# Closing, projection, norm and rotation between the last two attentions in one block, norm by pairs of tiles on GpSimd and VectorE

**Profiler page.** One profiled execution on the slowest core, in us unless ns is written; L12 is line 12 of the kernel. 1 busy time (PEld: TensorE's weight loads), 2 busy tenths in 40 slices (PEclk: granted clock), 3 DMA queues, 4 the chain that ended last, 5 costly groups with the idle time before them and its releaser, 6 DMA issues. The chain is left out here.

```text
span 4088.3 us, 84716 instructions
## 1 busy us (share of the span) xinstructions
PE 3628.5 (89%) x32526; PEld 2735.4 (67%) x32526; DVE 2350.7 (57%) x5487; ACT 1946.6 (48%) x3116; POOL 983.4 (24%) x1701
## 2 busy tenths in 40 slices
PE   5789998998979998898897999889899799888998
PEld 3468666776657766676665786567676577656776
DVE  6554586655436458665543645856544355585656
ACT  5952356344664336534566432653456642364421
POOL 4502132313210213221321021422232001242212
PEclk7999999998989999999998999999999899999999
DMA  5620000101212000100221200010021120001012
GB/s 186 238 83 32 6 2 4 52 1 55 82 40 85 24 1 2 53 3 1 71 68 48 93 6 1 2 55 1 1 94 50 42 93 6 1 2 45 2 58 95
DMA packets 59505, 182.55 MB, mean 45 GB/s; under 512 B 8534, under 2 KB 10328, under 8 KB 54520
## 3 DMA queue, kind: packets, MB, share of 16 engines
q1 hardware_dynamic: 59128, 177.43, 12.1%
HBM read 148.44 MB, written 28.97 MB: 43 GB/s over the span
## 5 line engine op out<-in xcount | busy, mean ns | idle before, releaser
L788 DVE TENSOR_REDUCE a_MX<-a_S 128x1 f32<-128x512 f32 (+2 forms) x864 | 445.5, 552 | 68.1 <-PE a_S L599 55.6
L732 ACT ACTIVATE a_P<-a_S 128x1024 f32<-128x1024 f32 (+1 forms) x360 | 333.1, 939 | 290.4 <-PE a_S L572 289.9
L1332 ACT ACTIVATE next_a_P<-next_bank 128x1024 f32<-128x1024 f32 (+1 forms) x240 | 225.3, 939 | 238.9 <-PE next_bank L1260 197.9
L595 PE MATMUL a_S<-a_KT,a_QT 96*128 96x512 bf16 (+2 forms) x864 | 284.8, 332 | 42.3 <-DVE a_MX L788 39.7
L572 PE MATMUL a_S<-a_QT,a_KT 99*128 99x128 bf16 (+6 forms) x1680 | 283.2, 276 | 3.8 <-ACT a_P L732 2.6
L2728 POOL TENSOR_TENSOR h_hl<-h_g,h_hh 128x512 fp32r<-128x512 f32 (+1 forms) x102 | 131.1, 1286 | 451.9 <-DVE h_hh L133 451.9
L1339 ACT ACTIVATE next_a_P<-next_a_P 128x1024 f32<-128x1024 f32 (+1 forms) x240 | 231.4, 966 | 0.0
L635 PE MATMUL a_O<-a_P,a_Vh 128*32 128x128 f32 (+1 forms) x5184 | 224.6, 276 | 4.4 <-POOL a_P L336 3.0
L336 POOL TENSOR_SCALAR_AFFINE_SELECT a_P<-a_P 128x128 f32<-128x128 f32 (+2 forms) x360 | 126.3, 363 | 365.2 <-ACT a_P L732 342.8
L1284 PE MATMUL next_bank<-next_a_P,next_a_Vh 128*32 128x128 f32 x3456 | 150.8, 290 | 55.6 <-ACT next_a_P L1339 39.4
L635 PEld LDWEIGHTS a_O<-a_P,a_Vh 128*32 128x32 f32 (+1 forms) x5184 | 182.0, 118 | 24.2 <-issue 11.4
(11 more groups left out here) (1155 smaller groups left out, 10389.7 us busy)
## 6 DMA issues: line engine op xcount, KB each, us to landing
h_shares<-gates SPq DMA_DIRECT2D x48, 256.0 KB, 4.4
f3uph<-cut_wup_h SPq DMA_DIRECT2D x12, 768.0 KB, 6.3
f3upl<-cut_wup_l SPq DMA_DIRECT2D x12, 768.0 KB, 7.7
f_w0f<-tern_w0f SPq DMA_DIRECT2D x6, 1024.0 KB, 6.2
f3dnh<-cut_wdn_h SPq DMA_DIRECT2D x15, 384.0 KB, 3.3
f3dnl<-cut_wdn_l SPq DMA_DIRECT2D x15, 384.0 KB, 3.9
X<-in_x SPq DMA_DIRECT2D x8, 512.0 KB, 3.6
out_tokens<-X SPq DMA_DIRECT2D x8, 512.0 KB, 2.6
```

The costliest lines, as they stand in the source:

```text
L595: last = nc.tensor.matmul(dst, QT[0:ROWS, u, 0, qb * P:(qb + 1) * P], KT[0:ROWS, u if kper else 0, 0, a * P:e * P], start=True, stop=(e <= ...
L732: nc.scalar.activation(Pb[(u * NS + s) % NPB][:, 0:w], src[:, 0:w], ACT.Exp, scale=50.0 if cap else scale).then_inc(exp_done, 1)
L788: nc.vector.tensor_reduce(MX[:, qb, (a // 4):(a // 4) + 1], S1[(u * NC + ci) % 2][:, 0:(e - a) * P], AX.X, ALU.max).then_inc(mx_taken, 1)
L1332: nc.scalar.activation(self.Pb[g % self.NPB][:, 0:w], self.Sp[g % 2][:, 0:w], ACT.Tanh, scale=0.25 / 50.0).then_inc(self.tanh_done, 1)
```

**Starting point.**

| | before |
|---|---|
| median of 3 runs (lowest to highest) | 4086.45 us (4086.44 to 4089.6) |
| the profiled execution: its own time / its span | 4090.05 us / 4088.3 us |
| granted TensorE clock, mean | 0.969 |
| busy PE / VectorE / ScalarE / GpSimd | 89% / 57% / 48% / 24% |
| busy in 2707 to 2729 us: PE, VectorE, ScalarE, GpSimd | 18.84, 10.06, 12.92, 0.93 of 22 us |
| busy in 2729 to 2742 us | 9.97, 0.43, 6.80, 0.00 of 13 us |
| busy in 2742 to 2765 us | 19.74, 15.32, 2.86, 15.87 of 23 us |

**Computes.**

```python
def _L2_ffn_ref(x, Wa, Wp, w_std, w_rec):
    ...
    y = out.transpose(0, 2, 1, 3).reshape(Bx, Tx, C)
    return y @ Wp

def _L3_attn_ref(x, q_proj, k_proj, v_proj, o_proj, q_norm, k_norm):
    ...
    def rmsnorm(x, w):
        var = jnp.mean(jnp.square(x), axis=-1, keepdims=True)
        return x * jax.lax.rsqrt(var + EPS) * w

    def apply_rope(x):
        ...
        x1, x2 = (x[..., :half], x[..., half:])
        return jnp.concatenate([x1 * cos - x2 * sin, x1 * sin + x2 * cos], axis=-1)
    ...
    k = rmsnorm(x @ k_proj.T, k_norm)
    q = rmsnorm((x @ q_proj.T).reshape(B, L, H, HD), q_norm)
    v = x @ v_proj.T
    ...
    q = apply_rope(q)
    k = apply_rope(k)
    ...
x = _layernorm(x + _L2_ffn_ref(x, L2_ffn_Wa, L2_ffn_Wp, L2_ffn_w_std, L2_ffn_w_rec), axis=-1)
x = _layernorm(x + _L3_attn_ref(x, L3_attn_q_proj, L3_attn_k_proj, L3_attn_v_proj, L3_attn_o_proj, L3_attn_q_norm, L3_attn_k_norm), axis=-1)
```

**Modification.** A new class `Follow` holds the projection and the norm; `close_layer` takes it as `follow` and calls its steps for each tile, in the programs of its own block. TensorE projects tile t as soon as its turned parts are written, four tiles behind the product of the closing; ScalarE takes it out one tile later. The norm goes by pairs of tiles: GpSimd rotates and normalises the pairs 0 and 1, VectorE the pairs 2 and 3, and VectorE sums the squares of all four. The projection takes two of the eight PSUM banks, so that the banks of products and of turned tiles are 2 and 2 instead of 3 and 3. The closing moves out of the `Core` of the attention before it into that of the one behind it, the loads that stood with the projection move along, and both attentions write `Y0`. Of the products into spare banks 12 are left, behind the last projection.

```diff
--- before.py
+++ after.py
-def norm_rope(nc, core, name, QK, SQ, nh, D, cosw, sinw, eps_in, PT):
...
+class Follow:
+    def __init__(self, nc, c, core, name, XT, W, parts, W_loaded=None, norm=None):
+        S = lambda n: core.sem(f"{name}_{n}")
+        self.nc, self.XT, self.W, self.parts, self.W_loaded, self.norm = nc, XT, W, parts, W_loaded, norm
+        self.projected, self.moved = S("projected"), S("moved")
+        if norm:
+            self.QK, self.nh, self.D, self.cosw, self.sinw = norm
+            shape = [P, NT, self.nh * self.D]
+            self.SQ = c.enter_context(sbuf(nc, name + "_sq", shape, F32))
+            self.RT = c.enter_context(sbuf(nc, name + "_rot", shape, F32))
+            self.R = c.enter_context(sbuf(nc, name + "_rms", [P, NT, self.nh], F32))
+            self.summed, self.rooted, self.inverted = S("summed"), S("rooted"), S("inverted")
+            self.v_link, self.p_link = S("v"), S("p")
+    def place(self, c, name, n):
+        self.banks = [c.enter_context(psum(self.nc, f"{name}_f{i}", [P, CH], F32)) for i in range(n)]
+    def project(self, pe, t, taken):
+        if t == 0 and self.W_loaded:
+            pe.wait_ge(*self.W_loaded)
+        pe.wait_ge(taken, t + 1)
+        for j, (a, e, pieces) in enumerate(self.parts):
+            n = t * len(self.parts) + j
+            if n >= len(self.banks):
+                pe.wait_ge(self.moved, n - len(self.banks) + 1)
+            mms = [m for k in range(KC) for m in pairs([x[:, k, t * P:(t + 1) * P] for x in self.XT],
+                                                       [w[:, k, a:e] for w in self.W])]
+            for i, (x, w) in enumerate(mms):
+                last = self.nc.tensor.matmul(self.banks[n % len(self.banks)][:, 0:e - a], x, w, start=(i == 0),
+                                             stop=(i == len(mms) - 1))
+            last.then_inc(self.projected, 1)
+    def move(self, act, t):
+        nc = self.nc
+        for j, (a, e, pieces) in enumerate(self.parts):
+            n = t * len(self.parts) + j
+            act.wait_ge(self.projected, n + 1)
+            src = self.banks[n % len(self.banks)]
+            if self.norm:
+                nc.scalar.activation(self.SQ[:, t, :], src[:, 0:self.nh * self.D], ACT.Square)
+            for u, v, f in pieces:
+                last = nc.scalar.activation(f(t), src[:, u:v], ACT.Copy)
+            last.then_inc(self.moved, 1)
+    def tiles(self, g):
+        return slice(2 * g, 2 * g + 2)
+    def sums(self, dve, links, g):
+        nc, at = self.nc, self.tiles(g)
+        dve.wait_ge(self.moved, 2 * g + 2)
+        links(nc.vector.tensor_reduce(self.R[:, at, :], self.SQ[:, at, :].rearrange("p t (h d) -> p t h d", d=self.D),
+                                      AX.X, ALU.add))
+        nc.vector.tensor_scalar(self.R[:, at, :], self.R[:, at, :], 1.0 / self.D, 1e-6, ALU.mult,
+                                ALU.add).then_inc(self.summed, 1)
+    def root(self, act, g):
+        act.wait_ge(self.summed, g + 1)
+        at = self.tiles(g)
+        self.nc.scalar.activation(self.R[:, at, :], self.R[:, at, :], ACT.Sqrt).then_inc(self.rooted, 1)
+    def inverse(self, dve, g):
+        dve.wait_ge(self.rooted, g + 1)
+        at = self.tiles(g)
+        self.nc.vector.reciprocal(self.R[:, at, :], self.R[:, at, :]).then_inc(self.inverted, 1)
+    def rotate(self, eng, links, g):
+        at, D, h2, nq = self.tiles(g), self.D, self.D // 2, self.nh - 1
+        q4 = self.QK[:, :, :].rearrange("p t (h d) -> p t h d", d=D)
+        r4 = self.RT[:, :, :].rearrange("p t (h d) -> p t h d", d=D)
+        for s, (u, v) in enumerate(((0, nq), (nq, self.nh))):
+            for half in range(2):
+                to, other = slice(half * h2, (half + 1) * h2), slice((1 - half) * h2, (2 - half) * h2)
+                step = links if (s, half) == (1, 1) else links.later
+                step(eng.tensor_tensor(r4[:, at, u:v, to], q4[:, at, u:v, other],
+                                       self.sinw[:, at, s, to].unsqueeze(2).broadcast_to([P, 2, v - u, h2]), ALU.mult))
+        for s, (u, v) in enumerate(((0, nq), (nq, self.nh))):
+            step = links if s else links.later
+            step(eng.tensor_tensor(q4[:, at, u:v, :], q4[:, at, u:v, :],
+                                   self.cosw[:, at, s, :].unsqueeze(2).broadcast_to([P, 2, v - u, D]), ALU.mult))
+        links(eng.tensor_tensor(self.QK[:, at, :], self.QK[:, at, :], self.RT[:, at, :], ALU.add))
+    def gpsimd(self, pool):
+        links = Links(pool, self.p_link)
+        for g in range(2):
+            pool.wait_ge(self.moved, 2 * g + 2)
+            self.rotate(self.nc.gpsimd, links, g)
+            self.normalise(pool, self.nc.gpsimd, links, g)
+    def normalise(self, eng, ops, links, g):
+        eng.wait_ge(self.inverted, g + 1)
+        at = self.tiles(g)
+        q4 = self.QK[:, at, :].rearrange("p t (h d) -> p t h d", d=self.D)
+        links(ops.tensor_tensor(q4, q4, self.R[:, at, :].unsqueeze(3).broadcast_to([P, 2, self.nh, self.D]), ALU.mult))
 def close_layer(nc, core, name, X, XT, identf, eps, product, gates=None, out=None, light=False,
-                turning=None, front=None, arrives=None, loads=()):
+                turning=None, front=None, arrives=None, loads=(), follow=None,
+                fill=None):
@@ -1389,12 +1415,15 @@
         S("made"), S("added"), S("v"), S("var"), S("root"), S("scaled"), S("normed"), S("turned"),
         S("high_taken"), S("taken"), S("stored"))
     with ExitStack() as c:
-        NB = 3 if turning else 4
+        NB = (3 if turning else 4) - (1 if follow else 0)
+        NBT = 2 if follow else NB
         bank = lambda n: c.enter_context(psum(nc, f"{name}_{n}", [P, CH], F32))
-        full = [[bank(f"{n}{i}") for i in range(NB)] for n in ("ps", "tp")]
+        full = [[bank(f"{n}{i}") for i in range(m)] for n, m in (("ps", NB), ("tp", NBT))]
         ps, tp = ([b[:, 0:C] for b in banks] for banks in full)
         if front:
             front.place(c, *full)
+        if follow:
+            follow.place(c, name, 2 if turning else 3)
         if turning:
             Y, YT, NG = turning
             at = {t: s * NG + g for t, (s, g) in tile_places(NG).items()}
@@ -1404,7 +1433,7 @@
         MV = c.enter_context(sbuf(nc, name + "_mv", [P, NT, 2], F32))
         RS = c.enter_context(sbuf(nc, name + "_rs", [P, NT], F32))
         NM = c.enter_context(sbuf(nc, name + "_nm", [P, NT], F32))
-        turned_tile = lambda t: tp[t % NB][:, :].rearrange("p (k n) -> p k n", k=KC)
+        turned_tile = lambda t: tp[t % NBT][:, :].rearrange("p (k n) -> p k n", k=KC)
         place = lambda i, t: XT[i][:, :, t * P:(t + 1) * P]
         summed = lambda t: ps[t % NB][:, :] if light else X[:, t, :]
         with nc.Block() as block:
@@ -1414,10 +1443,10 @@
                     pe.wait_ge(normed, t + 1)
                     if front and t < NB:
                         front.wait_bank(pe, t)
-                    if t >= NB:
-                        pe.wait_ge(taken, t - NB + 1)
+                    if t >= NBT:
+                        pe.wait_ge(taken, t - NBT + 1)
                     for k in range(KC):
-                        last = nc.tensor.transpose(tp[t % NB][:, k * P:(k + 1) * P], X[:, t, k * P:(k + 1) * P],
+                        last = nc.tensor.transpose(tp[t % NBT][:, k * P:(k + 1) * P], X[:, t, k * P:(k + 1) * P],
                                                    identf[:, :])
                     last.then_inc(turned, 1)
@@ -1457,7 +1486,18 @@
                         turn_y(t + 2)
                     if out is None and t >= LAG:
                         turn(t - LAG)
-                if out is None:
+                    if follow and t >= LAG + 2:
+                        follow.project(pe, t - LAG - 2, taken)
+                if follow:
+                    for t in range(NT - LAG, NT):
+                        turn(t)
+                        follow.project(pe, t - 2, taken)
+                    for t in range(NT - 2, NT):
+                        follow.project(pe, t, taken)
+                    if follow.norm:
+                        pe.wait_ge(follow.moved, NT)
+                        core.busy(follow.banks[0], 12)
+                elif out is None:
                     for t in range(NT - LAG, NT):
                         if t == NT - 1:
                             core.busy(full[0][NT % NB], 6)
@@ -1467,6 +1507,7 @@
             @block.vector
             def _(dve):
                 links = Links(dve, link)
+                flinks = Links(dve, follow.v_link) if follow and follow.norm else None
                 if front:
                     front.vector(dve)
@@ -1504,10 +1545,24 @@
                         scales(t - 1)
                     if out is None and t >= LAG + 2:
                         take(t - LAG - 2)
+                    if follow and follow.norm:
+                        if t == NT - 2:
+                            follow.sums(dve, flinks, 0)
```

(59 more changed lines are left out.)

**Effect.** Run time stayed within half a per cent, up by 0.33%.

| | before | after |
|---|---|---|
| median (lowest to highest, 8 runs each) | 4087.53 us (4085.78 to 4092.92) | 4101.35 us (4099.84 to 4108.02) |
| ratio to before, 95% interval | | 1.0033 [1.0025, 1.0042] |
| span of the profiled execution | 4088.3 us | 4098.3 us |

What follows compares the result with a forecast made beforehand. No engine was taken to be full for long; each batch's 46.6 us stretch was all on the path. Terms gave 45.8 plus about 1 us for the clock, 46.8 a batch, a microsecond more over four batches: 4088 us, range 4072 to 4105.

Steps and rivals of the forecast that it cites:

- likeliest case: Whole kernel: time within 0.2% of the kernel before, chance 0.37.
- All of it is on the path: Closing's first transpose to last normalisation: all 46.6 us a batch delay the next attention, which starts behind a barrier.
- The gap of the Core's end stays: End of a Core section, moved ahead of the closing: TensorE's idle gap remains, 2 us a batch.
- Opening to the first normalisation: Start of the fused block, through the first tile's normalisation: 5.7 us a batch.
- Two banks make a tile cost 3.3, then 3.8 us: Closing's other six tiles: about 3.3 us each instead of 1.8, 3.8 with a projection in the loop; 19.6 us altogether.
- The tail to the last projected tile off ScalarE: From the last statistics: a serial chain of normalise, turn, split, project and copy, estimated at 11.5 us.
- two pairs on VectorE: End of the block, after the last projected tile: about 3.5 us a pair, 7 us for both.
- About 1 us for TensorE at a lower granted clock: Added to each batch's sum: about 1 us for a lower TensorE clock behind longer idle stretches.
- The base: The batch of the kernel before used for comparison: 46.6 us from the closing's first transpose to the last normalisation.
- The strongest way to slower: VectorE queues behind GpSimd's 3 us operations and TensorE enters attention at the lower clock: 4 us a batch, 4102 us.

**Why the prediction was right in its range and wrong in its likeliest case.**

The forecast was 4088 us, with a range of 4072 to 4105, and slower by over 0.2% had the smallest of its three chances, 0.31. Measured were 4101.35 us, 0.33% above the kernel before.

The main cause, outright: the losses that the change brought are larger than what it hides. Two of them an edit undid. TensorE enters the next attention at the lower clock (granted 0.51), because the fused block leaves it idle for 6.4 to 7.7 us while VectorE normalises its two pairs: 9.1 us over four batches. And the closing has two PSUM banks for its products instead of three: with the third bank back the fused block took 14.7 us less, where without it, at 186.99 us in four batches, it isn't shorter than the three stages that it replaces (181.91). With 44 instead of 12 products behind the last projection, which keep the clock at 1.00, the changed kernel took 4090.88 us instead of 4101.35; with the third bank back, 4093.50; with both, 4080.74, below the 4087.56 of before. A third loss no edit touched: in three of four batches the block's opening, too, ran below the full clock, 6.3 us in all.

- **"All of it is on the path": right up to the next attention's first exponential, not shown for the total.** From the attention's end to that exponential the stretch went from 335.80 to 352.80 us over four batches. Behind the first transposes of the keys nothing made up for the delay: to the first exponential it was 134.27 and 134.01 us. The median rose by 13.8 us and not by 17.0.
- **The gap of the Core's end stays: right.** Forecast 2 us a batch, measured 7.14 / 4 = 1.8 us ahead of the first transpose, where it had been 0.3.
- **Opening to the first normalisation, 5.7 us as before: right in the third batch alone** (2718.43 - 2712.75 = 5.7). In the others it took 7.2 to 8.1 us at a granted clock of 0.63 to 0.76. TensorE idles 2.3 to 2.6 us ahead of it instead of 0.9; that this gap brings the clock down is likely but not shown, since the third batch has it too.
- **Two banks make a tile cost 3.3, then 3.8 us: right in size, partly wrong in cause.** From the first normalisation to the last statistics: forecast 19.6, measured 2738.77 - 2718.43 = 20.3, and the same in every batch. The banks are behind the first part alone. Tiles 5 to 7 stayed at 4.0 us with three banks too, since the low part of a turned tile, which TensorE waits for in its own order, is made on VectorE behind the next tile's statistics.
- **The tail to the last projected tile off ScalarE, estimated at 11.5 us, and two pairs on VectorE, 7 us: two misses that nearly cancel.** The tail took 11.3 us in the third batch (2750.04 - 2738.77) and 9.5 in the others; the pairs ended 8.2 us behind it (2758.28 - 2750.04), in the others 9.5. Together that is 19.5 and 19.0 for 18.5. Part of the pairs' time is GpSimd: the four sine products of a pair took 1.91 us while GpSimd normalised its last pair and 0.95 us without it, and in the other batches sine and cosine products lost 2.25 us. The Trainium skill, in "SBUF — State Buffer", section "SBUF: two separate sides", has VectorE operations with two inputs in SBUF and GpSimd's reads exclude each other for a whole instruction; the trace agrees, by those 1.91 against 0.95 us.
- **"About 1 us for TensorE at a lower granted clock": the term that failed.** It was sized without looking at what stands at the head of the attention: 18 products of fixed number, in order ahead of the transposes of the keys. At granted clock 0.51 they took 5.96 us in the first batch, and up to 6.00 in the others, instead of 3.37, and the transposes came 22.65 / 4 = 5.7 us behind the start instead of 3.4, 2.3 us a batch. With the 6.3 / 4 = 1.6 us of the opening the term is 3.8 us a batch instead of 1. The Trainium skill, in "TensorE: Matmul & The Clock Gate", section "What's actually happening", says that the low clock is the default state and activity releases it; the trace agrees, 0.51 behind idle time and 1.00 where 44 products filled it.
- **The base was off.** The prediction compared with the batch that it had read, 46.6 us. Over all four batches the same distance, from the closing's first transpose to the last write of queries and keys, was 181.91 / 4 = 45.5 us; three were at 45.1, and the one read had TensorE at 0.88 granted clock around its projection where the others had 1.00. That alone hid about a microsecond a batch.
- **The strongest way to slower, 4102 us, is what happened, and its number is in part luck.** It named two things, 4 us a batch together: VectorE's short operations behind GpSimd's long ones, and TensorE entering the attention at the lower clock. The clock was 2.3 us a batch at that place. VectorE's delay beside GpSimd was 2.25 us in three batches and 0.96 in one, an estimated 7.7 us in all if the whole of it delays the block's end; no run took it away. That the total still came out at 4101.35 is luck: the stretch grew by 17.0 us, and the rest of the kernel, which the prediction left alone, took 7.0 us less in the profiled execution.

What stays open is how much of a local saving reaches the total. With the third bank the block gained 14.7 us and the kernel 7.9; with most of the products taken out of the kernel before, the stretch grew by 5.1 us and the median did not rise (4085.64 against 4087.56). In the profiled executions the rest of the kernel, the same stages, was 3741.1 to 3757.9 us long. The profiled execution is not the only sign: if the stretch takes as long in every run as in the profiled one, the medians leave an estimated 3743 to 3758 us for the rest, longest again with the third bank alone. That spread is as large as the change's 13.8 us.

**What to carry to other kernels.**

When stages that kept TensorE at work, even with idle products, are fused, look at what TensorE does in the last microseconds of the new block and what stands at the head of the next: a fixed number of products there took up to 1.8 times as long at the lower clock, in front of real work. Look at the head of the new block as well: here its opening ran below the full clock in three of four batches. When a fused stage needs PSUM, take the bank from the ring that has slack (here the one that turns the attention's output, where one bank instead of two cost less than the third product bank gave) and not from the one whose slot is freed only after the next tile's statistics. And read a stage in every batch before comparing with it: before, the batch that was read was 1.5 us longer than the others, and after, it was 1.0 to 2.0 us shorter.

**What the runs showed of the hardware.**

From the first product of the experts to GpSimd's first instruction in the next batch's attention of 16 heads, the six kernels run the same code. It took 608.9 to 618.1 us, over three batches of six profiled executions, and TensorE's granted clock differed at the same place in the program. The windows 65 to 75 us behind the first product of the experts, first batch, in the changed kernel with 44 products and in the one with three banks:

```profile
960.00:970.00 10.00, 8.19 (x54) 6.27 (x53) 7.09 (x12) 4.10 (x5) 4.30 (x4) 1.00 0.01 2
```

```profile
956.80:966.80 10.00, 10.00 (x66) 7.90 (x64) 4.09 (x8) 1.63 (x2) 1.72 (x2) 0.69 0.03 11
```

The first has the full clock, the second is at 0.69. The stretch to the next attention took 612.6 us in the first and 618.1 us in the second, in code that an edit does not touch. Over all eighteen stretches, the ten with the full clock in that window took 608.9 to 613.3 us and the eight with 0.67 to 0.83 took 611.8 to 618.1, so the longer ones go with a lower clock there; no run set that clock alone. Which of the two an edit upstream brings about could not be told from these runs.
